# Last maxima of attention turned ahead of an output projection; routing: expert mask in two additions, places of the last eight tiles in one set

## The chip, the cores and the metric

The kernel runs on one core of a Trainium2 chip. A core has five engines that run side by side and wait for each other through semaphores: PE (TensorE, matrix products; its weight loads are listed apart as PEld), DVE (VectorE), ACT (ScalarE), POOL (GpSimd) and SP (SyncE, which here only issues transfers). The metric is the time of one execution on the device in microseconds (us), as the median of several executions.

## What is computed

Eight batches of 256 tokens with 512 features go through a cross attention and then through a mixture of 32 experts, each with a residual. Cut to what matters here:

```python
x = x + xattn(layernorm(x), ctx, ctx, Wq, Wk, Wv, Wfc, bfc)   # 32 heads of 16, 8 groups of keys and values
x = x + ffn(layernorm(x))

def ffn(x):                                  # 2048 tokens
    logits = x @ gate_w.T                    # 32 experts
    rw = softmax(logits)
    _, sel = top_k(sigmoid(logits), 4)       # four experts per token
    w = take_along_axis(rw, sel) ; w = w / w.sum(-1)
    large = sum over e of (silu(x @ Wg[e]) * (x @ Wu[e]) * w_e) @ Wd[e]
    small = the same with the 16 small experts, expert sel // 2
    return large + 0.05 * small
```

## The kernel before, in words

The program has three stages, `attention`, `route` and `experts`, each a block of its own: all engines finish a block before any begins the next. Nothing reorders instructions. On each engine they run in the order in which they are written, and each helper writes its own `wait_ge` ahead of what it issues.

**Attention** goes through the batches b = 0 to 7 and in each through 16 steps j, two heads a step. The softmax needs the row maxima before the exponentials. So the scores are made twice: `scores_for_max` (L710) for the maxima, eight steps ahead, and `scores` (L724) once more, with the negated maximum brought in as two extra rows of the product's operand `qst`. Four steps (eight heads) make a chunk of maxima, and a chunk takes this way: DVE's `row_max` (L519) writes `mx`; PE's `transpose_max` (L746) turns it into the PSUM tile `turn`; DVE's `split_max` (L527, L529) writes `nm`; SP's `stack_max` (L222) moves it into `qst` with four transfers; and `scores` of the first step of the chunk waits for these (`m_ready`). Chunk 31 is the last of batch 7: it is turned at step 9 and needed at step 12. The exponentials are ACT's (L398), the products with the values PE's `values` (L740), whose result ACT copies to `xo` (L382) before PE turns it back (`transpose_values`, L753), and DVE's `weigh` (L539, L542) divides. `turn` is shared by all these transposes, so `transpose_max` at step 9 also waits for `weigh(b, 0)` (`ovt_empty`). The output projection of the batch before, `project_out(b - 1, t, cs)` (L768), is put between these steps in parts: for t = 0 part 0 at step 7, part 1 at step 8, parts 2 and 3 at step 9.

**Routing** takes 16 tiles of 128 tokens in four groups (GT = 4, NG = 4). For a group, `largest(g)` on DVE finds the four best experts of each token, writes `oh` (for each of the four choices a row of 32 with a one at the chosen expert), and sums the four rows to `mask`. PE's `places(g)` counts with `mask` how many tokens stand ahead of a token in its expert (`pos_ps`, `tab_ps`). `rows(g)` on DVE multiplies `oh` with these counts (`pr`, L1348), sums over the experts (`placef`, L1350), and makes the place and the row in its tile from it (`place`, `ri`, `rf`, L1351 to L1353). `weights(g)` on DVE (L1340 to L1342) needs ACT's exponentials `e4` (L1158) and releases POOL's four instructions of that group (L1116 to L1124). PE's `turn_oh(g)` (L1245) transposes `oh`, ACT's `oh_evac(g)` copies the result to `ohT` (L1154), and when all four are there PE makes from `ohT` where each token's expert begins (L1294); DVE adds it to `jf` and gets `qf` (L1415). ACT's `rows(g)` turns `rf` into one-hot rows `rown` for tiles 0 to 9 (L1165, L1168), `numbers(t)` does so for tiles 10 to 15 (L1149) from DVE's `ohr` (L1412). DVE's `ohq` (L1417) and `rown` meet in 64 products on PE (L1301), four a tile, from which DVE writes the tables `tok` and `dst` (L1421 to L1426). With them the experts begin.

**Experts** gather the tokens of a tile by `tok`, multiply them with the expert's weights on PE, and add the results to the output by `dst`.

The lines that the change and the steps below touch are in these functions:

Of the kernel before, what the change touches and what calls it, by code (L numbers as in the profile page):

```python
# [5 lines left out]
ALU = mybir.AluOpType  # L6
ACT = mybir.ActivationFunctionType
AX = mybir.AxisListType
F32 = mybir.dt.float32
# [5 lines left out]
P = 128  # L15
# [29 lines left out]
def attention(nc, x_in, ctx_in, wq, wk, wv, wfc, bfc, xs, ident, new, out, xd, kept, xd_stored, gw, gate_w,  # L45
# [4 lines left out]
    with ExitStack() as ctx:  # L50
# [100 lines left out]
        def chunk_at(b, j):  # L151

            return b * NC + j // CH + 1
# [498 lines left out]
        def _(pe):  # L652
# [91 lines left out]
            def transpose_max(n):  # L744
                pe.wait_ge(max_done, (n + 1) * 2 * CH)
                pe.transpose(turn[:, 0:P], mx[n % 2][:, :], ident[:, :]).then_inc(mt_full, 1)  # L746
# [25 lines left out]
            def side_items(b, j):  # L772
# [72 lines left out]
                    if b:  # L845
                        project_out(b - 1, 0, (1,))
                if j == 9:
                    if b:
                        project_out(b - 1, 0, (2, 3))
                    pe.wait_ge(ovt_empty, b * C + 1)  # L850
                    transpose_max(chunk_at(b, j))
                if j == 11 and b < NB - 2:
                    if b:
                        pe.wait_ge(fc_empty, (b - 1) * TT + 1)
                    else:
                        pe.wait_ge(qp_empty, q_counts(b + 2, 0) + 1)
                    project_q(b + 2, 1, (0, 1, 2))
# [133 lines left out]
def route(nc, gw, gw_loaded, xs, ident, new, xd, out, tabs, wts, W, w_loaded, kept, xd_stored):  # L991
# [5 lines left out]
    with ExitStack() as ctx:  # L997
# [28 lines left out]
        number, minus = sb("number", [P, NT], F32), sb("minus", [P, NT], F32)  # L1026
        away = [sb(f"away{i}", [P, K_, P], F16) for i in range(2)]
        oh = sb("oh", [P, NT, K_, E_], F32)
        pr = sb("pr", [P, GT, K_, E_], F32)
        m1, m2 = sb("m1", [P, GT, E_], F32), sb("m2", [P, GT, E_], F32)  # L1030
        mask = sb("mask", [P, NT, E_], BF16)
        upper = sb("upper", [P, P], BF16)
        ones = sb("ones", [P, P], BF16)
# [38 lines left out]
        def of(g):  # L1072

            return slice(g * GT, (g + 1) * GT)
# [53 lines left out]
        def _(act):  # L1128
# [23 lines left out]
            def oh_evac(g):  # L1152
                act.wait_ge(ohT_full, g + 1)
                act.copy(ohT[:, of(g), :], xt_ps[g % 2][:, :].rearrange("p (t n) -> p t n", t=GT)).then_inc(ohT_ready, 1)  # L1154

            def exponentials(g):
                act.wait_ge(d4_ready, g + 1)
                act.activation(e4[:, of(g), :], d4[:, of(g), :], ACT.Exp).then_inc(e4_ready, 1)  # L1158
# [36 lines left out]
            oh_evac(1)  # L1195
            oh_evac(2)
            exponentials(NG - 1)
            rows(1)
            oh_evac(NG - 1)
            rows(2)  # L1200

            act.wait_ge(w_ready, NG)
# [103 lines left out]
        def _(dve):  # L1306
            made = [0]

            def done(ins):

                made[0] += 1
                ins.then_inc(step, 1)
                dve.wait_ge(step, made[0])

            def largest(g):
# [14 lines left out]
                                       idf[:, of(g), :].rearrange("p t k -> p (t k)").unsqueeze(2)  # L1330
                                       .broadcast_to([P, GT * K_, E_]), ALU.is_equal).then_inc(oh_ready, 1))
                dve.wait_ge(oh_ready, g + 1)
                dve.tensor_tensor(m1[:, :, :], oh[:, of(g), 0, :], oh[:, of(g), 1, :], ALU.add)
                done(dve.tensor_tensor(m2[:, :, :], oh[:, of(g), 2, :], oh[:, of(g), 3, :], ALU.add))
                dve.tensor_tensor(mask[:, of(g), :], m1[:, :, :], m2[:, :, :], ALU.add).then_inc(mask_ready, 1)

            def weights(g):

# [3 lines left out]
                dve.tensor_tensor(w4[:, of(g), :], e4[:, of(g), :], r4[:, of(g), :].broadcast_to([P, GT, K_]),  # L1342
                                  ALU.mult).then_inc(w4_ready, 1)

            def rows(g):

                dve.wait_ge(pos_full, g + 1)
                done(dve.tensor_tensor(pr[:, :, :, :], oh[:, of(g), :, :],  # L1348
                                       pos_of(g).unsqueeze(2).broadcast_to([P, GT, K_, E_]), ALU.mult))
                done(dve.tensor_reduce(placef[:, of(g), :], pr[:, :, :, :], AX.X, ALU.add))  # L1350
                done(dve.tensor_copy(place[:, of(g), :], placef[:, of(g), :]))  # L1351
                done(dve.tensor_scalar(ri[:, of(g), :], place[:, of(g), :], P - 1, None, ALU.bitwise_and))
                dve.tensor_scalar(rf[:, of(g), :], ri[:, of(g), :], -1.0, None, ALU.mult).then_inc(rf_ready, 1)  # L1353

            dve.memset(eps[:, :], EPS)
            for t in range(LATE, NT):
# [37 lines left out]
            done(dve.tensor_reduce(end[:, :], end_x[:, :], AX.X, ALU.add))  # L1394
            dve.tensor_scalar(past[:, :], iota_s[0:E_, :], end[:, :], None, ALU.is_ge).then_inc(ends_ready, 1)
            weights(NG - 1)
            rows(NG - 2)
            rows(NG - 1)

            done(dve.tensor_scalar(ji[:, :, :], place[:, :, :], 7, None, ALU.arith_shift_right))  # L1400
            done(dve.tensor_copy(jf[:, :, :], ji[:, :, :]))
# [379 lines left out]
```

## Time and profile before

| | us |
|---|---|
| median of 3 executions (lowest, highest) | 1033.66 (1032.88, 1033.78) |
| the profiled execution, its own time | 1033.05 |
| its span, first to last instruction | 1031.3 |
| PE busy in the span | 972.6 (94%) |
| DVE, ACT, POOL busy | 552.0, 313.3, 300.0 |
| mean granted clock of TensorE | 0.979 |

The span is divided by the blocks: attention to 395, routing to 446, experts from there. A row of the timeline gives the start in us from the span's start, the duration, the engine, the line and what is written from what, how many instructions are merged in it, and in brackets how long the engine had been idle before and what ended that. Matrix products with 32-bit operands show twice as many matmul records as the code writes. Of a merged row the duration is that of the whole run of instructions.

### The profile page before, as it was taken

The page shows a single profiled execution, that of the slowest core. Times are in us where ns is not written, and L with a number is a line of the kernel's source. Part 1 is how long each engine was busy: PE and PEld are TensorE (multiplying, and loading weights), DVE is VectorE, ACT ScalarE, POOL GpSimd, SP SyncE. Part 2 cuts the span into 40 slices and gives each one's busy share as a digit, 9 for nine tenths or more (in the row PEclk, how much of TensorE's full clock was granted, in tenths as well). Part 3 has the DMA queues.
Part 4 walks back from the last instruction along what each step waited for, and adds up shares of the span by engine and source line. Part 5 has one row for each costly group of instructions (what it writes and reads, how often), then busy time and mean ns, then how long its engine had stood idle before and what let it go on. Part 6 is the DMA issues. An engine that isn't in the chain of part 4 may idle for free.

```text
span 1031.3 us, 18909 instructions
## 1 busy us (share of the span) xinstructions
PE 972.6 (94%) x5188; PEld 624.0 (61%) x5189; DVE 552.0 (54%) x1390; ACT 313.3 (30%) x632; POOL 300.0 (29%) x397
## 2 busy tenths in 40 slices
PE   8789999999999898379999999999999999999995
PEld 7556666676666445256666666666666666666663
DVE  5577777777767726953444444344444434444441
ACT  2245455555545554821111111111111111111111
POOL 3011101010110001323434344443434444343433
PEclk9999999999999999679999999999999999999999
DMA  6163144241323017347897998989888898889654
GB/s 225 37 169 79 59 102 103 74 105 53 89 72 90 25 42 264 155 102 187 220 247 186 250 266 220 256 220 247 220 207 223 232 242 252 223 217 259 125 111 83
DMA packets 102683, 168.51 MB, mean 163 GB/s; under 512 B 15536, under 2 KB 65840, under 8 KB 98288
## 3 DMA queue, kind: packets, MB, share of 16 engines
q1 hardware_dynamic: 36624, 103.11, 31.8%
q0 software_dynamic: 17872, 43.58, 22.2%
q10 hardware_dynamic: 48144, 21.25, 7.6%
q8 instruction: 27, 0.44, 0.2%
q14 instruction: 16, 0.13, 0.0%
HBM read 101.56 MB, written 29.36 MB: 127 GB/s over the span
## 4 chain that ended last, share of the span: by engine, by line
PE 54%; DMA 1%; ACTq 0%; issue 0%; DVE 0%; POOL 0%; ACT 0%; DVEq 0%; POOLq 0%
PE y_ps L1692 19%; PE g_ps L1675 16%; PE u_ps L1675 16%; PE at_ps L1684 2%; DMA out_x<-yb,yidx 0%; ACTq L1554 0%; DMA xg<-xd,tok 0%; DMA stage<-xb 0%; DVE xb L1616 0%; POOL out_x L1528 0%; POOL xg L1514 0%; ACT yb L1565 0%; DVE xT L1623 0%; DVEq L1598 0%; DVE wn L1600 0%
## 5 line engine op out<-in xcount | busy, mean ns | idle before, releaser
L1692 PE MATMUL y_ps<-W,aT 128*128 x468 | 213.7, 592 | 0.2 <-DVE aT L1594 0.2
L1528 POOL DMA_INDIRECT out_x<-yb,yidx x78 | 124.9, 1602 | 251.9 <-ACT yb L1565 153.3
L519 DVE TENSOR_REDUCE mx<-s 128x2 f32<-128x512 f32 x256 | 163.4, 682 | 60.4 <-PE s L710 59.7
L1675 PE MATMUL g_ps<-W,xT 128*128 x624 | 182.6, 436 | 1.2 <-ACT xT L1575 1.2
L398 ACT ACTIVATE pt<-stp 128x512 f32<-128x512 f32 x256 | 139.1, 596 | 146.2 <-PE stp L724 145.5
L1675 PE MATMUL u_ps<-W,xT 128*128 x624 | 180.8, 433 | 0.0
L1675 PEld LDWEIGHTS u_ps<-W,xT 128*128 128x128 f32 x624 | 118.8, 190 | 49.6 <-issue 0.4
L1692 PEld LDWEIGHTS y_ps<-W,aT 128*128 128x128 f32 x468 | 88.8, 190 | 87.3 <-issue 75.1
L1675 PEld LDWEIGHTS g_ps<-W,xT 128*128 128x128 f32 x624 | 113.2, 191 | 38.9 <-issue 2.2
L1559 ACT ACTIVATE sg<-g_ps 128x320 f32<-128x320 f32 x78 | 34.1, 437 | 295.1 <-PE u_ps L1675 292.0
L1594 DVE COPY aT<-at_ps 128x384 f32<-128x384 f32 x78 | 43.5, 558 | 137.3 <-PE at_ps L1684 136.7
L1565 ACT COPY yb<-y_ps 128x512 f32<-128x512 f32 x78 | 45.7, 586 | 195.6 <-DMA out_x<-yb,yidx 122.9
L1628 DVE SCALAR_TENSOR_TENSOR a<-u_ps,wt,sg 128x192 f32<-128x192 f32 x78 | 32.5, 417 | 131.2 <-ACT sg L1559 131.2
L1514 POOL DMA_INDIRECT xg<-xd,gidx x79 | 79.7, 1009 | 64.8 <-POOL gidx L1510 63.0
L710 PE MATMUL s<-kst,qst 96*128 96x256 bf16 x512 | 81.5, 274 | 11.4 <-DVE mx L519 10.5
L1616 DVE STREAM_TRANSPOSE xb<-xg 128x512 f32<-128x512 f32 x80 | 87.2, 1090 | 0.0
L724 PE MATMUL stp<-qst,kst 98*128 98x256 bf16 x512 | 78.2, 275 | 4.6 <-DMA qst<-nm 4.5
L710 PEld LDWEIGHTS s<-kst,qst 96*128 96x128 bf16 x512 | 43.6, 97 | 52.4 <-DVE mx L519 25.9
L740 PE MATMUL ov<-pt,vx 128*32 128x256 f32 x1024 | 69.4, 389 | 1.9 <-ACT xo L382 1.9
L724 PEld LDWEIGHTS stp<-qst,kst 98*128 98x128 bf16 x512 | 49.1, 98 | 18.5 <-DMA qst<-nm 5.7
L1684 PEld LDWEIGHTS at_ps<-ident,a 128*128 128x128 f32 x234 | 30.3, 141 | 44.7 <-issue 42.1
L679 PE MATMUL side<-xnT,Wq 128*128 128x256 f32 x224 | 54.9, 385 | 0.0
(211 smaller groups left out, 896.2 us busy)
## 6 DMA issues: line engine op xcount, KB each, us to landing
W<-in_wts SPq DMA_DIRECT2D x32, 1280.0 KB
W<-in_wts SPq DMA_DIRECT2D x32, 768.0 KB
stage<-xb ACTq DMA_DIRECT2D x320, 64.0 KB
qst<-q SPq DMA_DIRECT2D x42, 256.0 KB, 5.0
xs<-in_x SPq DMA_DIRECT2D x8, 512.0 KB, 3.4
ctxT<-in_ctx SPq DMA_DIRECT2D x8, 512.0 KB, 4.1
out_x<-xs SPq DMA_DIRECT2D x16, 256.0 KB, 2.2
kst<-k SPq DMA_DIRECT2D x48, 64.0 KB, 2.1
```

What stands on the lines that cost most here:

```text
L398: act.activation(pt[g % 2][:, 2 * (j % 2) + r, :, :], stp[n % STP][:, :, :], ACT.Exp, scale=DH ** -0.5).then_inc(exp_done, 1)
L519: dve.tensor_reduce(mx[j // CH % 2][:, h:2 * G:G], s1[r][:, :, :], AX.X, ALU.max)\
L679: m = pe.matmul(side[:, k * S:(k + 1) * S], Wq[:, c, (2 * n + k) * P:(2 * n + k + 1) * P], xnT[:, c, :], start=(c == 0), stop=(c == C - 1))
L710: m = pe.matmul(s1[r][:, t, :], qst[b % 2][0:ROWS_QK, head(j, r), t * P:(t + 1) * P], kst[b % 2][0:ROWS_QK, head(j, r) // C, :], start=Tru ...
L724: m = pe.matmul(stp[n % STP][:, t, :], kst[b % 2][0:ROWS_ST, head(j, r) // C, t * P:(t + 1) * P], qst[b % 2][0:ROWS_ST, head(j, r), :], st ...
L740: m = pe.matmul(ov[c * VW:(c + 1) * VW, g % 2, :], vx[b % 2][:, t, g % 2 * C + c, :], pt[(b * G + g) % 2][:, c, t, :], start=(t == 0), sto ...
L1514: pool.indirect_dma_start(xg[p][:, :], None, xd[:, :], bass.IndirectOffsetOnAxis(rows, 0))\
L1528: pool.indirect_dma_start(out[:, :], bass.IndirectOffsetOnAxis(yidx[p][:, :], 0), yb[p][:, :], None, compute_op=ALU.add).then_inc(y_added, ...
L1616: dve.transpose(xb[p][:, :], xg[p][:, 0:D].rearrange("t (c q j) -> t j c q", c=C, j=QB)).then_inc(turned, 1)
L1675: m = pe.matmul(ps_[p][:, 0:IW], xT[p][:, c, :], W[:, bass.ds(buf, 1), (2 * c + g) * IW:(2 * c + g + 1) * IW] .rearrange("p a f -> p (a f) ...
L1684: m = pe.transpose(at_ps[:, c, :], a[p][:, c * P:(c + 1) * P], ident[:, :])
L1692: m = pe.matmul(y_ps[:, :], aT[p][:, c, :], W[:, bass.ds(buf, 1), GW + c * D:GW + (c + 1) * D].rearrange("p a d -> p (a d)"), start=(c == ...
```

## The change

Three things are changed.

In the last batch (b = 7) PE's `transpose_max` of step 9 stands ahead of `project_out(6, 0, (2, 3))`; in the other batches the order is as it was.

In routing, `mask` is made by two additions a group: one adds choices 0 and 1 to choices 2 and 3 (`m12`, 256 elements a partition), one adds the two halves. The DVE step `rows` takes a number of groups: for groups 2 and 3 the two multiplications stand behind each other and the reduction and the three small steps run once over eight tiles; `rf_ready` rises by 2 behind the last. Groups 0 and 1 are as before.

On ACT, `oh_evac(3)` stands ahead of `rows(1)`.

```diff
                 if j == 9:
-                    if b:
+                    if 0 < b < NB - 1:
                         project_out(b - 1, 0, (2, 3))
                     pe.wait_ge(ovt_empty, b * C + 1)
                     transpose_max(chunk_at(b, j))
+                    if b == NB - 1:
+                        project_out(b - 1, 0, (2, 3))
...
-        pr = sb("pr", [P, GT, K_, E_], F32)
-        m1, m2 = sb("m1", [P, GT, E_], F32), sb("m2", [P, GT, E_], F32)
+        pr = sb("pr", [P, 2 * GT, K_, E_], F32)
+        m12 = sb("m12", [P, GT, 2, E_], F32)
...
             exponentials(NG - 1)
+            oh_evac(NG - 1)
             rows(1)
-            oh_evac(NG - 1)
             rows(2)
...
-                dve.tensor_tensor(m1[:, :, :], oh[:, of(g), 0, :], oh[:, of(g), 1, :], ALU.add)
-                done(dve.tensor_tensor(m2[:, :, :], oh[:, of(g), 2, :], oh[:, of(g), 3, :], ALU.add))
-                dve.tensor_tensor(mask[:, of(g), :], m1[:, :, :], m2[:, :, :], ALU.add).then_inc(mask_ready, 1)
+                done(dve.tensor_tensor(m12[:, :, :, :], oh[:, of(g), 0:2, :], oh[:, of(g), 2:4, :], ALU.add))
+                dve.tensor_tensor(mask[:, of(g), :], m12[:, :, 0, :], m12[:, :, 1, :], ALU.add).then_inc(mask_ready, 1)
...
-            def rows(g):
-
-                dve.wait_ge(pos_full, g + 1)
-                done(dve.tensor_tensor(pr[:, :, :, :], oh[:, of(g), :, :],
-                                       pos_of(g).unsqueeze(2).broadcast_to([P, GT, K_, E_]), ALU.mult))
-                done(dve.tensor_reduce(placef[:, of(g), :], pr[:, :, :, :], AX.X, ALU.add))
-                done(dve.tensor_copy(place[:, of(g), :], placef[:, of(g), :]))
-                done(dve.tensor_scalar(ri[:, of(g), :], place[:, of(g), :], P - 1, None, ALU.bitwise_and))
-                dve.tensor_scalar(rf[:, of(g), :], ri[:, of(g), :], -1.0, None, ALU.mult).then_inc(rf_ready, 1)
+            def rows(g, n=1):
+
+                ts = slice(g * GT, (g + n) * GT)
+                for i in range(n):
+                    dve.wait_ge(pos_full, g + i + 1)
+                    m = dve.tensor_tensor(pr[:, i * GT:(i + 1) * GT, :, :], oh[:, of(g + i), :, :],
+                                          pos_of(g + i).unsqueeze(2).broadcast_to([P, GT, K_, E_]), ALU.mult)
+                done(m)
+                done(dve.tensor_reduce(placef[:, ts, :], pr[:, 0:n * GT, :, :], AX.X, ALU.add))
+                done(dve.tensor_copy(place[:, ts, :], placef[:, ts, :]))
+                done(dve.tensor_scalar(ri[:, ts, :], place[:, ts, :], P - 1, None, ALU.bitwise_and))
+                dve.tensor_scalar(rf[:, ts, :], ri[:, ts, :], -1.0, None, ALU.mult).then_inc(rf_ready, n)
...
-            rows(NG - 2)
-            rows(NG - 1)
+            rows(NG - 2, 2)
```

On PE, steps 9 to 12 of batch 7 stood like this before (`stp` is a bank of scores, `side` the bank of the projection, `turn` that of the transposes):

```order
L740 MATMUL ov<-pt,vx 32x256 x8
L724 MATMUL stp<-qst,kst 128x256 x4
L768 MATMUL side<-Wfc,oT 128x512 x2
L746 MATMUL turn<-ident,mx 128x128
L724 MATMUL stp<-qst,kst 128x256 x4
```

and now:

```order
L740 MATMUL ov<-pt,vx 32x256 x8
L724 MATMUL stp<-qst,kst 128x256 x4
L746 MATMUL turn<-ident,mx 128x128
L768 MATMUL side<-Wfc,oT 128x512 x2
L724 MATMUL stp<-qst,kst 128x256 x4
```

The transpose of the maxima has moved ahead of the two products of the projection; nothing else has moved on PE.

On ACT, between the fourth tile of `rows(0)` and the tiles of `rows(1)`, there stood before (`ohT` is the copy of the turned `oh`, `e` the exponentials, `away` and `rown` one tile of `rows`):

```order
L1154 CAST ohT<-r_xt 128x512 x2
L1158 ACTIVATE e<-d 128x16
L1165 ACTIVATE away<-iota_r,rf 128x128 x4
L1168 ACTIVATE rown<-away,number,minus 128x512
```

and now:

```order
L1156 CAST ohT<-r_xt 128x512 x2
L1160 ACTIVATE e<-d 128x16
L1156 CAST ohT<-r_xt 128x512
L1167 ACTIVATE away<-iota_r,rf 128x128 x4
L1170 ACTIVATE rown<-away,number,minus 128x512
```

The fourth copy, which stood behind four tiles of `rows(1)`, is now ahead of them.

On DVE, `rows` of groups 2 and 3 stood like this before:

```order
L1348 TENSOR_TENSOR pr<-oh,pos_ps 128x512
L1350 TENSOR_REDUCE placef<-pr 128x16
L1351 CAST place<-placef 128x16
L1352 TENSOR_SCALAR ri<-place 128x16
L1353 TENSOR_SCALAR rf<-ri 128x16
L1348 TENSOR_TENSOR pr<-oh,tab_ps 128x512
L1350 TENSOR_REDUCE placef<-pr 128x16
L1351 CAST place<-placef 128x16
L1352 TENSOR_SCALAR ri<-place 128x16
L1353 TENSOR_SCALAR rf<-ri 128x16
```

and now:

```order
L1351 TENSOR_TENSOR pr<-oh,pos_ps 128x512
L1351 TENSOR_TENSOR pr<-oh,tab_ps 128x512
L1354 TENSOR_REDUCE placef<-pr 128x32
L1355 CAST place<-placef 128x32
L1356 TENSOR_SCALAR ri<-place 128x32
L1357 TENSOR_SCALAR rf<-ri 128x32
```

Ten instructions have become six, with four of them over twice the elements.

## Rows read from the trace of the kernel before

**Rows 1.** Windows of two stages: us, busy time by engine (instructions), granted clock, DMA share, GB/s

```profile
425.00:450.00 25.00, 12.71 (x101) 9.22 (x101) 19.29 (x56) 18.09 (x41) 4.63 (x7) 0.58 0.11 23
475.00:500.00 25.00, 25.00 (x90) 15.80 (x89) 10.85 (x30) 3.66 (x7) 9.54 (x15) 1.00 0.95 262
```

**Rows 2.** Timeline of the last batch's steps 8 to 14: start, duration, engine, line

```profile
365.65 0.42 DVE L542 TENSOR_TENSOR o<-turn,rec 128x256 f32<-128x256 f32 x1
...
367.46 1.88 PE L768 MATMUL side<-Wfc,oT 128*128 128x512 f32 x4
...
369.18 0.27 PE L746 MATMUL turn<-ident,mx 128*128 128x128 f32 x1
...
369.49 0.28 DVE L527 TENSOR_SCALAR nm<-turn 16x128 bf16<-16x128 f32 x1 [3.42 <-PE turn L746]
...
371.74 1.09 ACT L398 ACTIVATE pt<-stp 128x512 f32<-128x512 f32 x2 [0.88 <-PE stp L724]
...
373.86 0.61 PE L724 MATMUL stp<-qst,kst 98*128 98x256 bf16 x4 [1.94 <-DMA qst<-nm]
374.35 1.08 ACT L398 ACTIVATE pt<-stp 128x512 f32<-128x512 f32 x2 [1.53 <-PE stp L724]
...
374.40 1.93 PE L740 MATMUL ov<-pt,vx 128*32 128x256 f32 x16
...
377.88 0.59 ACT L382 COPY xo<-ov 128x512 f32<-128x512 f32 x1
...
378.52 1.07 PE L740 MATMUL ov<-pt,vx 128*32 128x256 f32 x16 [0.45 <-ACT xo L382]
```

**Rows 3.** Windows of 2 us, columns as in rows 1

```profile
376.00:378.00 2.00, 2.00 (x12) 0.87 (x8) 0.00 (x0) 1.09 (x3) 0.00 (x0) 0.54 0.00 0
...
394.00:396.00 2.00, 0.59 (x6) 0.62 (x7) 1.61 (x9) 0.00 (x0) 0.58 (x4) 1.00 0.35 131
```

**Rows 4.** Timeline of the fourth group's mask on DVE

```profile
421.05 0.29 DVE L1333 TENSOR_TENSOR m<-oh 128x128 f32<-128x128 f32 x1
...
421.58 0.29 DVE L1335 TENSOR_TENSOR mask<-m 128x128 bf16<-128x128 f32 x1
```

**Rows 5.** Timeline of the places of groups 2 and 3, DVE and POOL

```profile
426.15 0.68 DVE L1348 TENSOR_TENSOR pr<-oh,pos_ps 128x512 f32<-128x512 f32 x1
...
427.50 0.45 POOL L1121 TENSOR_TENSOR wa<-wx 128x128 f32<-128x128 f32 x1
427.59 0.40 DVE L1351 CAST place<-placef 128x16 int32<-128x16 f32 x1
...
428.44 0.47 POOL L1124 TENSOR_TENSOR wrow<-wa,wb 128x128 f32<-128x128 f32 x1
428.51 0.68 DVE L1348 TENSOR_TENSOR pr<-oh,tab_ps 128x512 f32<-128x512 f32 x1
...
429.95 0.17 DVE L1351 CAST place<-placef 128x16 int32<-128x16 f32 x1
...
430.45 0.19 DVE L1400 TENSOR_SCALAR ji<-place 128x64 int32<-128x64 int32 x1
```

**Rows 6.** Timeline of the rest of routing, by engine

```profile
425.12 0.87 PE L1245 MATMUL r_xt<-ident,oh 128*128 128x128 f32 x4 [0.43 <-ACT ohT L1154]
...
425.35 0.23 ACT L1158 ACTIVATE e<-d 128x16 f32<-128x16 f32 x1
425.66 0.15 DVE L1340 TENSOR_REDUCE s<-e 128x4 f32<-128x16 f32 x1
...
433.53 0.56 ACT L1154 CAST ohT<-r_xt 128x512 bf16<-128x512 f32 x1
...
435.83 0.22 DVE L1415 TENSOR_TENSOR qf<-r_lg,jf 128x64 f32<-128x64 f32 x1
...
436.79 7.51 PE L1301 MATMUL tab_ps<-ohq,rown 128*128 128x96 f16 x64 [2.05 <-DVE ohq L1417]
...
438.04 3.77 ACT L1149 ACTIVATE rown<-ohr,number 128x512 f16<-128x512 f16 x6
```

## The prediction

> **What bounds the kernel now.** I read the windows of the stages first. In the experts PE is busy in every microsecond and DVE in 10.85 of 25, while in the second half of routing PE is busy for only half of the time and DVE for 19.29 of 25 [rows 1]. So three questions come in order: what does the tail of attention wait for, what sets the end of routing, and does the experts' stage pass an earlier start on? The last is quick. The stage begins when all engines have left routing, and then PE runs without a gap, so a start that is so much earlier ends so much earlier.
>
> In attention I looked in the timeline of the last batch for places where PE waits. There is one long wait: 1.94 us before the scores of step 12, ended by the transfers of chunk 31 into `qst` [rows 2]. Before batch 7 the steps still hold scores for later maxima and projections for later batches; here nothing is left to fill the gap. ACT waits 1.53 us behind it for the same scores [rows 2]. So the path goes through chunk 31: transpose on PE at 369.18, split on DVE at 369.49, transfers, scores at 373.86, exponentials at 374.35 [rows 2].
>
> In routing DVE has hardly a pause in its second half [rows 1], and at the end the 64 products on PE wait for its `ohq` [rows 6]. What DVE saves there counts, as long as nothing else has to be waited for.
>
> **The transpose ahead of the projection.** PE runs the two products of `project_out(6, 0, (2, 3))` from 367.46 and the transpose at 369.18 [rows 2]. Turned round, the transpose can begin at 367.46, that is 1.72 us earlier, if what it waits for is there: `weigh(7, 0)` ended at 365.65 + 0.42 = 366.07 [rows 2], and the last row maximum came before it on the same engine. Behind it nothing is in the way: DVE had stood idle for 3.42 us before its split [rows 2], and SP has nothing to do but wait for this split. From transpose to scores it was 373.86 - 369.18 = 4.68 us; kept, the scores of step 12 can begin at 367.46 + 4.68 = 372.14. PE's own work up to there is the same in either order, so it arrives at 373.86 - 1.94 = 371.92 as before, and 0.22 us of the wait remain.
>
> What is late next is ACT: the exponentials of step 11 end at 371.74 + 1.09 = 372.83 [rows 2], and those of step 12 begin behind them and not at 374.35, a gain of 1.52. On PE there is a second gain, from the clock. The products with the values at 374.40 took 1.93 us, the same ones at 378.52 took 1.07 [rows 2]: after the wait the granted clock was 0.54 in 376 to 378 [rows 3], the lower of the two levels (1.2 GHz against 2.4). With 0.22 us of waiting I expect no fall. Then, from rows 2 alone: values of step 12 from 372.9 to 373.9 (1.07), scores of step 13 at 373.9, exponentials 0.49 later as at 373.86 and 374.35, so 374.39 to 375.47 (1.08), copy `xo` to 376.06 (0.59), values of step 14 at 376.1. Before, these began at 378.52. That is **2.4 us**, of which 1.5 come from the transfers and 0.9 from the clock, and everything behind it (PE at full clock, its next steps the same) shifts with it.
>
> The projection itself ends some 0.3 us later. It is waited for by DVE's `add_out(6, 0)`, then by SP's store of that tile; DVE stands idle for several microseconds in those steps, so I take nothing for that.
>
> **The mask.** The first of the three additions begins at 421.05, the last at 421.58 [rows 4], 0.53 us later. An addition of 128 elements takes 0.29 [rows 4], a multiplication of 512 takes 0.68 [rows 5]: 1.02 ns an element, so one addition of 256 takes about 0.42 (an estimate between these two rows), with the wait behind it 0.45. The gain is 0.08 us a group; the bounds are a loss of 0.05 (two full durations, 0.58) and a gain of 0.24 (256 elements at the price of 128). On the path it brings nothing, however: the reduction of `weights(3)` at 425.66 needs the exponentials of that group, which ACT ends at 425.35 + 0.23 = 425.58 [rows 6], and ACT comes to them from four tiles of `rows(0)` that no DVE step holds up. So the three groups on the path save 0.24 us and DVE waits just as long at `weights(3)`. I take 0, with 0.1 either way.
>
> **The places of eight tiles in one set.** From the first multiplication at 426.15 to `ji` at 430.45 it took 4.30 us [rows 5]: 2.36 for the first set, 1.94 for the second. In the second set multiplication and reduction together take 429.95 - 428.51 = 1.44, so 0.72 each with its wait, and the three small steps take 430.45 - 429.95 = 0.50 [rows 5]. The new set: a first multiplication (0.68 at most, since nothing waits between the two), a second (0.72), a reduction of 1024 elements (0.72 and 512 more at 1.02 ns: 1.24), and the three small steps over 32 elements (0.54): 3.18 us. The gain is **1.1 us**; the bounds are 0.8, if the small steps cost what they cost in the first set, and 1.6, if the reduction costs no more than now.
>
> The first set was 0.42 us longer than the second because its small steps were slow: the cast took 0.40 at 427.59 while POOL added from 427.50 to 427.95, and 0.17 at 429.95 with POOL done [rows 5]. Both ended together (427.99 against 427.95). The Trainium skill, SBUF — State Buffer, section "Who interferes with whom", says that a cast in a two-port mode and a GpSimd instruction exclude each other, the later one standing still until the earlier is done. The trace agrees with that here (0.40 against 0.17); by that rule the new cast is slowed only until POOL's last addition is over. In rows: the new cast comes at 426.15 + 2.64 = 428.79, POOL's last addition ends at 428.44 + 0.47 = 428.91 [rows 5], so at most 0.12 is lost, which is within the 1.1.
>
> **The copy on ACT.** The last `ohT` copy (0.56 us) stood at 433.53 [rows 6]; the bases follow it on PE within a microsecond, and `qf`, which DVE reaches only behind all `ohr`, began at 435.83. With DVE 1.1 us earlier `qf` would come at 434.73, close behind these bases; with the copy moved they are there long before. So this part brings nothing by itself, and takes away what would be next. Its price: the transposes that it copies end on PE at 425.12 + 0.87 = 425.99, and ACT is free at 425.58 [rows 6]. ACT waits there about 0.5 us, and queued behind are four tiles of `rows(1)`, two of `rows(2)`, the transfer of the weights and `numbers`, which ended at 438.04 + 3.77 = 441.81 [rows 6] and will end at about 442.3. PE needs the last of them for the last of 16 tiles: 436.79 + 7.51 - 0.47 = 443.83 [rows 6], 1.1 earlier now, 442.7. The margin is 0.4 us, so the wait is hidden, though ACT is then close to being the bound.
>
> **The sum.** 2.4 + 0 + 1.1 + 0 = 3.5 us. The profiled execution took 1033.05, 1.75 more than its span of 1031.3; that part is untouched, so it becomes 1029.55. It lies 0.6 below the median of 1033.66. I take the 3.5 us from the median: 1030.16, so **1030.2**.
>
> **Rivals.** *The clock does not count.* PE was busy for only 0.59 of the 2 us from 394 to 396, too, and the granted clock was 1.00 [rows 3], so a wait of more than 1.4 us does not always bring it down, and in the timed executions it may have stayed up at step 12. The Trainium skill, TensorE: Matmul & The Clock Gate, section "Part 1: The HAM clock gate (the "warmup" mystery)", says that the point of the change is not tied to the kernel's start and differs between executions. Rows 2 and 3, with one fall and one stay, agree. By rows alone: before, values at 374.40 would take 1.07, scores at 375.4, exponentials 375.9 to 377.0, copy to 377.5, values at 377.6; after, 376.1 as above. Attention gains 1.5, the sum is 2.6, the time 1031.1. Chance 0.20.
>
> *The wait stays.* If the transpose is held at `ovt_empty` or the transfers at SP, attention gains nothing: 1033.66 - 1.1 = 1032.6. Against it stand the 366.07 and the 3.42 us of idle DVE. Chance 0.07.
>
> *ACT takes routing's gain.* If its wait at the moved copy is 1.5 us or more, `numbers` ends too late and the 1.1 us go: 1031.3. Chance 0.10.
>
> *Slower: the same wait grows.* The moved copy holds `rows(1)`, `rows(2)` and `numbers` behind it. Each microsecond of waiting above 0.9 (0.5 expected, 0.4 of margin) ends routing one later; from 0.9 + 3.5 = 4.4 us the kernel loses. If the copy could not run before its old time, it would wait 433.53 - 425.58 = 7.95, which gives 1033.66 - 3.5 + 7.05 = 1037.2. For it: the transposes stand on PE behind the counts and the third group's transposes. Against: they did end at 425.99. Chance 0.04.
>
> *More.* Routing's end and the first experts run at a low clock, 0.58 in 425 to 450 [rows 1]; another phase of the clock could give back as much as at step 12, 0.9: 1029.3. Chance 0.04.
>
> **How the numbers follow.** My forecast has 0.55, the five others 0.20, 0.07, 0.10, 0.04 and 0.04. Low is the last case with the scatter of the runs before, 0.4: 1028.9. High takes the clock rival and ACT's together, a gain of 1.5: 1032.2. About 0.11 lies above, a little below. A measurement tells 0.2% (2.1 us) from no change. Faster by more: 0.55 + 0.20 + 0.10 + 0.04, less 0.04 for the second and third together, 0.85; same 0.07 + 0.04 = 0.11; slower 0.04.
>
> **What would show it.** Right: the transpose of chunk 31 directly behind the scores of step 9, under 0.5 us of waiting at step 12, the values there at 1.07 us and a granted clock of 1.00; routing 1.1 us shorter, the six steps of the new set in 3.2 us; `weights(3)` no earlier against ACT's exponentials; the ACT wait at the fourth copy near 0.5 us, and `ohq` still pacing PE's 64 products. Wrong: a wait before step 12 that is as long, a clock that falls elsewhere in the tail, products on PE that wait for `rown`.

## The result, and the profile after

The changed kernel took 1031.57 us in the median of 11 executions (1028.15 to 1033.20), the kernel before on the same chip 1033.78 (1031.89 to 1035.85): 2.2 us less. The ratio estimated from all runs is 0.9964 with a 95% interval of 0.9952 to 0.9977; it is not the quotient of the two medians, which is 0.9979. A second comparison, on another chip, gave 1030.38 (10 executions) against 1033.23 (18), ratio 0.9963 (0.9945 to 0.9981), 2.85 us less. So the change is a gain. By the medians it is smaller than the 3.5 us of the sum, but the intervals (2.4 to 5.0 us, and 2.0 to 5.7) hold 3.5 as well: the times alone do not show that anything is missing. The profiled execution of after took 1028.99, with a span of 1027.2. The executions of one kernel differ by 4 us and more, so below the lengths of stages are compared, in the traces, and the times only say what is left of them.

The span became 4.1 us shorter. By stages, each from one event to the next in the two traces:

| stage (us) | before | after | difference | predicted |
|---|---|---|---|---|
| start to the values of step 8, batch 7 (code unchanged) | 366.01 | 365.09 | -0.92 | 0 |
| values of step 8 to routing's first transpose (below: the tail of attention) | 29.40 | 26.80 | -2.60 | -2.4 |
| routing, to the first transpose of the experts | 50.70 | 49.54 | -1.16 | -1.1 |
| the experts' first two tiles | 21.82 | 22.38 | +0.56 | 0 |
| the rest | 563.4 | 563.4 | 0 | 0 |

The last batch, in the timeline of after (start, duration, engine, line), where rows 2 show it before:

```profile
366.54 0.28 PE L746 MATMUL turn<-ident,mx 128*128 128x128 f32 x1
...
366.65 1.88 PE L768 MATMUL side<-Wfc,oT 128*128 128x512 f32 x4
...
366.85 0.28 DVE L527 TENSOR_SCALAR nm<-turn 16x128 bf16<-16x128 f32 x1 [1.70 <-PE turn L746]
...
370.82 2.06 ACT L398 ACTIVATE pt<-stp 128x512 f32<-128x512 f32 x4 [0.88 <-PE stp L724]
...
371.22 0.64 PE L724 MATMUL stp<-qst,kst 98*128 98x256 bf16 x4 [0.22 <-DMA qst<-nm]
...
371.95 1.07 PE L740 MATMUL ov<-pt,vx 128*32 128x256 f32 x16
...
375.00 1.07 PE L740 MATMUL ov<-pt,vx 128*32 128x256 f32 x16 [0.57 <-ACT xo L382]
```

The transpose is ahead of the projection, and the scores wait 0.22 us for the transfers where they waited 1.94. ACT now runs the exponentials of steps 11 and 12 without a pause (one row of four, 2.06 us), so it is ACT that is late next. The values of step 12 take 1.07 us, not 1.93. The windows of after, columns as in rows 1, show the clock there at 1.00 where rows 3 have 0.54, and in the second half of routing at half level throughout:

```profile
374.00:376.00 2.00, 1.39 (x18) 0.53 (x18) 0.00 (x0) 1.94 (x4) 0.00 (x0) 1.00 0.00 0
...
421.00:446.00 25.00, 13.23 (x102) 9.51 (x103) 18.64 (x54) 18.68 (x42) 4.84 (x7) 0.50 0.14 27
475.00:500.00 25.00, 25.00 (x87) 15.03 (x86) 9.70 (x26) 3.51 (x7) 10.22 (x14) 1.00 0.94 246
```

Routing in the timeline of after, against rows 4 to 6:

```profile
417.35 0.42 DVE L1335 TENSOR_TENSOR m<-oh 128x256 f32<-128x256 f32 x1
417.81 0.29 DVE L1336 TENSOR_TENSOR mask<-m 128x128 bf16<-128x128 f32 x1
...
421.59 1.09 PE L1247 MATMUL r_xt<-ident,oh 128*128 128x128 f32 x4 [0.66 <-ACT ohT L1156]
...
421.82 0.23 ACT L1160 ACTIVATE e<-d 128x16 f32<-128x16 f32 x1
422.08 0.17 DVE L1341 TENSOR_REDUCE s<-e 128x4 f32<-128x16 f32 x1
...
422.59 0.68 DVE L1351 TENSOR_TENSOR pr<-oh,pos_ps 128x512 f32<-128x512 f32 x1
422.71 0.59 ACT L1156 CAST ohT<-r_xt 128x512 bf16<-128x512 f32 x1 [0.66 <-PE r_xt L1247]
...
423.19 0.68 DVE L1351 TENSOR_TENSOR pr<-oh,tab_ps 128x512 f32<-128x512 f32 x1
...
423.91 1.22 DVE L1354 TENSOR_REDUCE placef<-pr 128x32 f32<-128x1024 f32 x1
...
424.89 0.45 POOL L1126 TENSOR_TENSOR wrow<-wa,wb 128x128 f32<-128x128 f32 x1
425.16 0.22 DVE L1355 CAST place<-placef 128x32 int32<-128x32 f32 x1
...
425.79 0.19 DVE L1403 TENSOR_SCALAR ji<-place 128x64 int32<-128x64 int32 x1
...
432.12 7.50 PE L1303 MATMUL tab_ps<-ohq,rown 128*128 128x96 f16 x64 [8.18 <-DVE ohq L1420]
...
435.29 3.77 ACT L1151 ACTIVATE rown<-ohr,number 128x512 f16<-128x512 f16 x6
...
439.12 0.29 PEld L1303 LDWEIGHTS tab_ps<-ohq,rown 128*128 128x128 f16 x4 [0.18 <-ACT rown L1151]
```

From the first multiplication to `ji` it is 425.79 - 422.59 = 3.20 us (4.30 before, 3.18 predicted). The first two additions became one of 0.42 us, but the reduction `s` (422.08) begins right behind ACT's exponentials, which end at 422.05: what the masks save, DVE waits there. ACT waits 0.66 us at the copy, and its last `rown` ends at 439.06. The weight load of PE's last tile begins at 439.12, so at most 0.06 us of margin is left. The 64 products still go at the pace of `ohq`, 7.50 us for 64 as before (7.51).

Then the experts. The first tile's products on PE, in the timeline of before:

```profile
452.30 4.03 PE L1675 MATMUL g_ps<-W,xT 128*128 x8 [1.20 <-ACT xT L1575]
456.13 2.43 PE L1675 MATMUL u_ps<-W,xT 128*128 x8
460.64 0.55 PE L1684 MATMUL at_ps<-ident,a 128*128 128x128 f32 x3 [2.08 <-DVE a L1630]
```

And in that of after:

```profile
447.77 4.63 PE L1678 MATMUL g_ps<-W,xT 128*128 x8 [0.87 <-ACT xT L1578]
452.19 3.06 PE L1678 MATMUL u_ps<-W,xT 128*128 x8
...
456.49 0.55 PE L1687 MATMUL at_ps<-ident,a 128*128 128x128 f32 x3 [1.24 <-DVE a L1633]
```

The same 16 products took 6.26 us from first to last before and 7.48 after, since the clock came back later in the tile. Some of that is hidden in the wait for `a` behind them, which shrank from 2.08 to 1.24.

### The profile page after: what moved, and what is told of

It reads as the page before. It is cut to its first block, busy times and chain, and to the rows that moved or that the text cites. A ratio compares the mean times of both kernels' runs of the same rounds, so it can differ in the third digit from the quotient of the medians.

```text
span 1027.2 us, 18902 instructions
## 1 busy us (share of the span) xinstructions
PE 973.1 (95%) x5188; PEld 624.8 (61%) x5189; DVE 551.2 (54%) x1382; ACT 313.3 (31%) x632; POOL 299.5 (29%) x397
## 4 chain that ended last, share of the span: by engine, by line
PE 55%; DMA 1%; issue 0%; ACTq 0%; ACT 0%; POOL 0%; DVE 0%; POOLq 0%
PE y_ps L1695 19%; PE g_ps L1678 17%; PE u_ps L1678 16%; PE at_ps L1687 2%; DMA out_x<-yb,yidx 0%; DMA xg<-xd,tok 0%; ACTq L1557 0%; POOL out_x L1531 0%; PE xt_ps L1663 0%; ACT yb L1568 0%; ACT xT L1578 0%; ACT sg L1562 0%; DVE a L1631 0%; DVE a L1633 0%; POOLq L1539 0%
```

## The experiments

My theory was the sum: 1.5 us of transfers and 0.9 of clock in attention, 1.1 us in routing, nothing from the mask and the copy. The rivals were that the clock does not count, that ACT takes routing's gain, and that part of the gain is given back behind routing.

**The turn alone.** Before, with the order of after on PE in batch 7.

```diff
-                    if b:
+                    if 0 < b < NB - 1:
                         project_out(b - 1, 0, (2, 3))
                     pe.wait_ge(ovt_empty, b * C + 1)
                     transpose_max(chunk_at(b, j))
+                    if b == NB - 1:
+                        project_out(b - 1, 0, (2, 3))
```

> The kernel before with the transpose of chunk 31 ahead of the projection in batch 7, and nothing else of the change. Measured in the trace from the values of step 8 of batch 7 to the first transpose of routing: 29.40 us in the kernel before, 26.80 in the changed one. My theory: the whole gain of attention is this part, so 26.8 here, and routing (first transpose to the first transposes of the experts) stays at 50.7; time 2.6 us under the kernel before, or 1.5 to 1.7 where the clock had not fallen there. Rival (the two parts lean on each other, the shorter tail only shifting a wait into routing): 26.8 in attention but routing longer than 51.2.

Measured: 1032.0 us (12 executions) against 1033.95 (29), ratio 0.9977 (0.996 to 0.9993). The tail of attention took 26.80 us, as in after, and routing 50.69, as in before. So all of the 2.6 us in attention belong to this part. In the medians 1.95 of them reach the time; the interval goes from 0.7 to 4.1.

**Routing alone.** After, with the order of before on PE.

```diff
-                    if 0 < b < NB - 1:
+                    if b:
                         project_out(b - 1, 0, (2, 3))
                     pe.wait_ge(ovt_empty, b * C + 1)
                     transpose_max(chunk_at(b, j))
-                    if b == NB - 1:
-                        project_out(b - 1, 0, (2, 3))
```

> The kernel before with the three changes in routing (mask in two additions, one set for eight tiles, the copy on ACT moved) and PE's order in attention as before. My theory: attention stays at 29.4 us (with the fall of the clock) or 28.5 (without), routing falls from 50.70 to 49.5, all of it between the fourth group's weights and the step behind the places (4.79 us before, 3.7 here); time about 1.1 us under the kernel before. Rival (ACT takes the gain): routing above 50.2, with products on PE that wait for the one-hot rows.

Measured: 1033.32 us (12 executions), ratio 1.0001 (0.9988 to 1.0015). Routing took 49.55 us, so its gain of 1.15 stands in the trace, and the time doesn't show it: the interval leaves room for 1.2 us at most, which just holds it. The tail took 29.32, with the clock fallen as in before. Timeline of this kernel:

```profile
371.69 0.61 PE L724 MATMUL stp<-qst,kst 98*128 98x256 bf16 x4 [1.95 <-DMA qst<-nm]
...
372.23 1.84 PE L740 MATMUL ov<-pt,vx 128*32 128x256 f32 x16
```

**The gap filled.** Before, with 14 identity transposes on PE ahead of the scores of step 12 of batch 7, into a bank that is not read any more. It changes nothing of the transfers and gives PE work while it waits.

```diff
                 for j in range(J):
+                    if b == NB - 1 and j == 12:
+                        for _ in range(14):
+                            pe.transpose(s1[0][:, 0, 0:P], ident[:, :], ident[:, :])
                     scores(b, j)
```

> The kernel before with 14 transposes of the identity put on PE ahead of the scores of step 12 in batch 7, into a bank that nothing reads any more: about 1.5 us of work inside the wait of 1.94. The chunk's transpose and its transfers come no earlier. My theory: of the gain of 2.6 us in attention about 0.9 is the clock alone. So here PE still waits until the transfers land, but the values of step 12 take 1.07 us and not 1.93, and values of step 8 to routing takes 28.4 to 28.6 where the kernel before has 29.40. Rival (the clock was no part, all of the gain is the earlier transfers): 29.3 to 29.5, with the values still at 1.9 or with the time lost again behind them.

Measured: 1032.92 us (12 executions), ratio 0.9997 (0.9983 to 1.0011). The tail took 28.33 us. The scores still wait for the transfers, but the values behind them take 1.07. Timeline:

```profile
371.45 1.69 PE L938 MATMUL s<-ident 128*128 128x128 f32 x14
...
373.56 0.61 PE L724 MATMUL stp<-qst,kst 98*128 98x256 bf16 x4 [0.41 <-DMA qst<-nm]
...
374.10 1.07 PE L740 MATMUL ov<-pt,vx 128*32 128x256 f32 x16
```

29.40 - 28.33 = 1.07 us is what the fallen clock cost in the profile of before, and 28.33 - 26.80 = 1.53 what the transfers did. That the transposes kept the clock up is not shown by this run: the kernel before, run once more below, kept it without them.

**The copy in its old place.** After, with `oh_evac(NG - 1)` behind `rows(1)` again.

```diff
             exponentials(NG - 1)
-            oh_evac(NG - 1)
             rows(1)
+            oh_evac(NG - 1)
             rows(2)
```

> The changed kernel with ACT's fourth copy back behind the four tiles of the second group. My theory: the copy then ends about 8 us later, the bases follow within a microsecond, and the product with them becomes what the last sum on DVE waits for: 0.1 to 0.4 us of idle time on DVE ahead of it, so routing takes 49.7 to 50.0 us where the changed kernel has 49.54. Rival (the move brings nothing, there is slack either way): no idle time there and 49.5. Second rival (the moved copy's wait on ACT costs more than it brings): under 49.4.

Measured, in one execution: 1031.03 us, routing 50.75. 1.11 of that lie between routing's first transpose and its first maximum (8.08 us against 6.97), where only this execution's clock fell, in code that is the same. Windows of this kernel:

```profile
394.00:396.00 2.00, 1.76 (x10) 1.40 (x9) 0.68 (x4) 1.74 (x5) 1.12 (x6) 0.65 1.01 270
396.00:398.00 2.00, 2.00 (x13) 1.59 (x16) 2.00 (x5) 1.22 (x3) 0.00 (x0) 0.50 0.96 338
```

Without it routing is 49.64, 0.1 longer than after's. From `ji` to `qf`, where the late copy was to be felt, it took 5.45 us against 5.38. So moving the copy is worth 0.07 us, less than the 0.1 to 0.4 expected: `qf` would otherwise have come just behind its bases.

**The mask alone.** Before, with the two additions.

```diff
-                dve.tensor_tensor(m1[:, :, :], oh[:, of(g), 0, :], oh[:, of(g), 1, :], ALU.add)
-                done(dve.tensor_tensor(m2[:, :, :], oh[:, of(g), 2, :], oh[:, of(g), 3, :], ALU.add))
-                dve.tensor_tensor(mask[:, of(g), :], m1[:, :, :], m2[:, :, :], ALU.add).then_inc(mask_ready, 1)
+                done(dve.tensor_tensor(m12[:, :, :, :], oh[:, of(g), 0:2, :], oh[:, of(g), 2:4, :], ALU.add))
+                dve.tensor_tensor(mask[:, of(g), :], m12[:, :, 0, :], m12[:, :, 1, :], ALU.add).then_inc(mask_ready, 1)
```

> The kernel before with the mask in two additions and nothing else. My theory: each of the groups saves 0.08 us on DVE, and the three that lie on the path give the 0.24 back where the last group's weights wait for ACT's exponentials. So from the fourth group's first maximum search to the counts 3.46 us (3.54 before), from the counts to the last group's weights 3.6 us (3.37 before), and routing 50.7 as before. Rival (the saving reaches the end of routing): 3.37 between counts and weights and routing 50.45.

Measured, in one execution: 1035.56 us, routing 50.65 against 50.70. From the fourth group's maxima to `up` (the step behind the weights of group 2) it got 0.07 shorter (3.54 to 3.47), and from `up` to the sum of `weights(3)` 0.17 longer (3.37 to 3.54). The mask's gain is swallowed by the wait for ACT. The tail of attention took 30.67 us here, with the clock at or near half level from 376 to 384 (0.63, 0.50, 0.50 and 0.66 in windows of 2 us), in code that this kernel shares with before.

**The exponentials earlier.** After, with ACT's exponentials of group 3 ahead of its second and third copy, so that DVE need not wait for them.

```diff
+            exponentials(NG - 1)
             oh_evac(1)
             oh_evac(2)
-            exponentials(NG - 1)
             oh_evac(NG - 1)
```

> The changed kernel with ACT's exponentials of the last group moved ahead of the copies of the second and third group, so that they are ready about a microsecond earlier. My theory: DVE then does not wait for them, counts to weights falls from 3.56 to 3.37 us; but ACT's last one-hot rows come no earlier, and they had a margin of only 0.1 us, so PE's last products wait for them and routing ends at 49.4 to 49.5 (49.54 in the changed kernel). Rival (DVE alone sets the end): 49.35. Rival (the exponentials were not what DVE waited for): 3.56 and 49.54.

Measured, in one execution: 1032.65 us. The wait is gone (`up` to the sum 3.37), and routing took 49.63 all the same. The products now wait for ACT. Timeline:

```profile
424.44 0.15 DVE L1341 TENSOR_REDUCE s<-e 128x4 f32<-128x16 f32 x1
...
425.35 0.58 ACT L1156 CAST ohT<-r_xt 128x512 bf16<-128x512 f32 x1 [0.78 <-PE r_xt L1247]
...
434.47 7.78 PE L1303 MATMUL tab_ps<-ohq,rown 128*128 128x96 f16 x64 [7.89 <-DVE ohq L1420]
...
441.13 0.29 PEld L1303 LDWEIGHTS tab_ps<-ohq,rown 128*128 128x128 f16 x4 [0.31 <-ACT rown L1151]
```

7.78 us instead of 7.50, and before the last tiles the weights wait 0.3 us for `rown`. ACT also waits a little longer at the fourth copy, 0.78 us for 0.66. So the margin on ACT, at most 0.06 in after, was used up as soon as DVE became 0.2 us faster, and routing came out 0.1 above the 49.4 to 49.5 expected.

**With one tile of rows ahead of the copy.** The kernel above, with the first tile of `rows(1)` put where ACT waited.

```diff
...
             oh_evac(2)
+            rows(1, 0, 1)
             oh_evac(NG - 1)
-            rows(1)
+            rows(1, 1, GT)
             rows(2)
```

> As the run with the early exponentials, and one tile of the second group's one-hot rows on ACT ahead of the fourth copy, so that ACT has work while PE still transposes for that copy. My theory: the 0.66 us that ACT waited there are filled, its last one-hot rows come 0.6 us earlier, and DVE sets the end again: routing 49.35. Rival (ACT's margin was no limit): the same time as the run with the early exponentials alone.

Measured, in one execution: 1030.99 us, routing 49.36, the 64 products 7.51. Here the 0.18 us that DVE no longer waits reach the end of routing (49.54 in after).

**All together, with fillers.** The kernel above, with 12 identity transposes ahead of a score of the first batch and 12 at the end of attention, and more of those that stand at the experts' start (`keep_clock(19)` for 16, and 4 behind the first tile's transposes): wherever the profiles showed a fall after a wait of PE.

```diff
+                if j == ENTRY - 1:
+                    for _ in range(12):
+                        pe.transpose(stp[2][:, 1, 0:P], ident[:, :], ident[:, :])
                 scores_for_max(0, j)
...
+            for _ in range(12):
+                pe.transpose(s1[0][:, 0, 0:P], ident[:, :], ident[:, :])
...
-            keep_clock(16)
+            keep_clock(19)
             transpose_x0()
+            keep_clock_g(4)
```

> The run before this one with transposes of the identity put into three waits of PE where a fall of the clock was seen to follow: 12 ahead of the sixth step of maxima in the first batch (a wait of 2.02 us), 12 at the end of attention (1.85 us), and in the experts 3 more ahead of the first tile and 4 behind its transpose. Theory: after the first wait the projections of batch 1 ran 5.30 us with the clock down and 3.62 where it had not fallen, so 1.7 us are saved in most executions; at the end of attention the clock fell in one of six profiles and cost 1.1; in the experts the first two tiles lose up to 1.7. Time 1.5 to 3.5 us under the changed kernel, and a narrower spread. Rival (the clock does not heed such work, or falls elsewhere): same time as the changed kernel, and the granted clock at half level again between 32 and 38 us.

Measured: 1029.78 us (6 executions) against 1033.4 (10), ratio 0.9966 (0.9953 to 0.9978). Routing 49.38. The profile shows no fall at 32 to 38 any more, and falls at 42 to 46, 62 to 66 and 455 to 459 instead. To see whether it is better than after, both were timed on one chip.

> The changed kernel itself, timed beside the next run on one chip. The traces give 2.6 us in attention where the clock fell before and 1.5 to 1.7 where it did not, 1.16 in routing, and 0.2 to 0.6 given back in the first two tiles of the experts where the clock is still down: 2.5 to 3.5 us under the kernel before, with a spread of some 4 us as in its first runs. Rival (the gain of routing is lost in the experts on the whole): 1.5 to 2.5.

> The kernel with the early exponentials, the tile ahead of the copy and the filled waits, timed beside the changed kernel on one chip. In its first runs it had 1029.78 us with a spread of 1.3 us. Theory: the filled wait of the first batch removes the fall of the clock that every profile but one showed there, worth 1.7 us, and routing's two steps on ACT 0.2: 1.4 to 2 us under the changed kernel. Rival (the earlier difference was one between chips): within 0.5 us of it.

Measured: after 1030.38 us (10 executions), with fillers 1029.47 (9), before 1033.23 (18); ratios to before 0.9963 (0.9945 to 0.9981) and 0.9963 (0.9946 to 0.9979). The medians differ by 0.9 us, less than the 1.4 to 2 expected, and the two can't be told apart by these runs. The second profile with fillers shows no fall of the clock at all ahead of routing. Routing took 49.53 and 49.36, the tail 26.81 and 26.80.

**Before and the turn alone once more.** The profiles so far hinted that the experts' first tiles are slower behind a shorter routing. Two more runs of kernels with the long routing were to show whether that is chance.

> The kernel before once more, for its first two tiles of the experts (from the first of the 16 transposes there to the transposes of the second tile's gated rows): 21.82 us in its profile, 21.97 and 22.14 in two runs with its routing, but 22.05 to 23.42 in seven profiles with the shorter routing. Theory (chance: where the clock falls there differs from execution to execution): anything from 21.8 to 23.5. Rival (a shorter routing makes these tiles slower): 21.8 to 22.2. Attention's tail 29.4, or 28.3 without a fall of the clock; routing 50.7.

> The run with only the transpose moved once more, for the same stretch. Theory (chance): 21.8 to 23.5. Rival (a shorter routing makes these tiles slower): 21.8 to 22.2. Attention's tail 26.8, routing 50.7.

Measured, in one execution each: 1032.39 and 1031.83 us; tails 28.32 and 26.81, routing 50.68 and 50.65, the first two tiles 21.89 in both. The first of them also settles the split in attention: it is the kernel before with the same wait of 1.94 us, and its clock did not fall. Its timeline:

```profile
374.15 0.61 PE L724 MATMUL stp<-qst,kst 98*128 98x256 bf16 x4 [1.94 <-DMA qst<-nm]
...
374.69 1.07 PE L740 MATMUL ov<-pt,vx 128*32 128x256 f32 x16
```

Its windows:

```profile
372.00:374.00 2.00, 0.21 (x2) 0.00 (x0) 0.49 (x2) 1.08 (x2) 0.00 (x0) 1.00 0.02 3
374.00:376.00 2.00, 1.85 (x23) 1.01 (x24) 0.00 (x0) 1.08 (x2) 0.00 (x0) 1.00 0.70 262
```

28.32 us without a fall, 29.40 with one, in one and the same kernel. The first two tiles of the experts over all 14 profiles, from their first transpose to that of the second tile's activations:

| routing | profiles | us |
|---|---|---|
| as before (50.6 to 50.7 us) | before, turn alone, gap filled, mask alone, before again, turn again | 21.82, 21.97, 22.14, 21.57, 21.89, 21.89 |
| 50.75, only its second half as in after | copy late | 22.35 |
| as after, or shorter | after, routing alone, exponentials early, with one tile, after again | 22.38, 22.05, 23.42, 22.34, 23.30 |
| shorter, and seven more transposes in these two tiles | with fillers, fillers again | 23.31, 23.29 |

The means of the first and the third line are 21.88 and 22.70: 0.8 us more, where routing gained 1.1. The fillers are kept apart because their edit lies in this very stretch. In all six of the first line the first 8 products take 3.92 to 4.11 us, and the clock is back at about their end (2.32 to 2.55 for the second 8). In after, routing alone, copy late and with one tile it rises only in the second 8 (4.63 for the first, as in after above). In the other four it is up before them (2.42 us), PE is done early, waits 3.67 to 3.84 us for `a`, and the clock falls in that wait. The timeline of one of these, after again (`sg` is ACT's SiLU, `xb` a turned tile, `stage` its transfer, which ACT issues):

```profile
450.53 2.42 PE L1678 MATMUL g_ps<-W,xT 128*128 x8 [1.18 <-ACT xT L1578]
451.54 5.40 ACTq L1557 DMA_DIRECT2D stage<-xb  x8
...
452.78 2.32 PE L1678 MATMUL u_ps<-W,xT 128*128 x8
...
453.31 1.09 DVE L1619 STREAM_TRANSPOSE xb<-xg 128x512 f32<-128x512 f32 x1
...
456.99 0.44 ACT L1562 ACTIVATE sg<-g_ps 128x320 f32<-128x320 f32 x1 [7.03 <-issue]
...
457.25 1.07 DVE L1619 STREAM_TRANSPOSE xb<-xg 128x512 f32<-128x512 f32 x1
458.25 0.37 DVE L1631 SCALAR_TENSOR_TENSOR a<-u_ps,wt,sg 128x192 f32<-128x192 f32 x1
...
458.94 0.90 PE L1687 MATMUL at_ps<-ident,a 128*128 128x128 f32 x3 [3.84 <-DVE a L1633]
...
459.63 3.46 PE L1678 MATMUL g_ps<-W,xT 128*128 x8
```

PE has made `u_ps` at 455.10, but ACT issues the transfers of tiles 1 and 2 (till 456.94) ahead of the SiLU, and DVE turns one more tile ahead of `a`. So a faster clock here buys nothing for the first tile, and after the longer wait the second tile's first products run at half level: 3.46 us for what took 2.34 in before. That a shorter routing makes these tiles slower is likely from two groups that barely overlap (22.14 and 22.05), but it is not shown: no run held the point at which the clock rises and changed the length, and copy late, whose routing was as long as before's, has 22.35. Why the clock rises when it does stays open. Giving ACT the SiLU first, or filling this wait, was not tried.

## Why the prediction was right or wrong

**The transpose ahead of the projection**: the mechanism was right at each place that it named. The wait left at step 12 was 0.22 us, as forecast, ACT was late next, and the values of steps 12 and 14 came at 371.95 and 375.00 where the prediction, shifted by the 0.92 us by which the code ahead ran faster, has 371.98 and 375.18. The stage gained 2.60 us, 2.4 were predicted; the transfers gave 1.53 (predicted 1.5) and the clock 1.07 (predicted 0.9). The step that missed is the clock's part as one certain size. With the gap open and nothing put into it, three profiles (before, routing alone, mask alone) show the fall and one (before again) does not; against the 28.33 us of the run with the gap filled it cost 1.07, 0.99, 2.34 and nothing. Of the nine profiles with the new order none shows a fall in the tail (26.80 or 26.81 us). The mean of the four costs is 1.1; that it lies near the 0.9 is luck, as the sum was read from one fall. The rival "the clock does not count" describes the execution without one to 0.02 us (28.32 to 26.80, 1.52), so forecast and rival are both true, each of some executions. Rows 2 and 3 are of one execution and could not show that it differs between executions; before and before again, the same kernel with the same wait, do.

**The mask**: right, 0. DVE saves 0.07 to 0.08 us a group, and waits 0.19 us longer between `up` and the sum of `weights(3)`; taking that wait away gave 0.18 us, and only with ACT's rows moved as well.

**The places in one set**: right, 3.20 us against 3.18, though two terms were off against each other: from its start to that of the next the first multiplication took 0.60 us (0.68 at most, by the sum), and the small steps took 0.63 (0.54). The cast lost little, as estimated (at most 0.12 us): it took 0.22 us for 32 elements and ended at 425.38, POOL's addition at 425.34. That agrees with the rule of the Trainium skill, SBUF — State Buffer, section "Who interferes with whom", that was weighed there.

**The copy on ACT**: 0 as predicted (0.07 with the copy moved back), but its price was sized too low. ACT waited 0.66 us, not 0.5, and the margin that was left is at most 0.06, where the prediction's 0.4 was meant to remain behind the wait. The rival "ACT takes routing's gain" was nearer than its chance of 0.10 says: 0.2 us more from DVE brought it about in part.

**What failed is the step that passes the gains on**: "a start that is so much earlier ends so much earlier". It was read from the window of 475 to 500 [rows 1], where PE has no gap. The stage's beginning, from 446 to 468, did not enter it; there PE waits 2.08 us for `a`, the clock is at half level for a part of it, and the two tiles took 0.56 us longer in after. In this pair of profiles half of routing's gain was lost there; that the shorter routing brings this about is likely from all the profiles (0.8 us between the means), but not shown. An estimate from the profiles: the tail's mean with the gap open is 29.43 us (four), with the new order 26.80, so 2.6; routing 1.1; less 0.8 makes 2.9 us. The medians gave 2.2 and 2.85, the ratios 3.7 and 3.8; these times can't tell 2.9 from 3.5. The rival "more" had the right place, the clock at the experts' first tiles, with the wrong sign.

The forecast of 1030.2 us was 1.4 too low for the first comparison (1031.57), within its range (1028.9 to 1032.2), and 0.2 too low for the second, and faster by over 0.2% came out, by little in the medians (2.2 us, where 0.2% is 2.1).

## What to carry to other kernels

A gain at the end of one stage has to be followed into the first microseconds of the next, not only into its steady part: that is where other engines fill the pipe, and a start that comes earlier meets the same waits. Before a gain in the clock is added to a sum, count in how many executions the fall is there; the same wait of 1.9 us was followed by a fall in some and not in others. Where an engine is off the path, write down its margin after the change (here at most 0.06 us), since that is what the next improvement will run into.

## What was not expected of the hardware

The place at which the clock falls is not a property of the kernel. With the same code up to there, it fell at 32 to 38 us in after and not in the kernel with routing alone, behind waits of PE of 2.02 and 2.03 us. The projection of batch 1 in the timeline of after:

```profile
32.23 0.39 PE L710 MATMUL s<-kst,qst 96*128 96x256 bf16 x2 [2.02 <-DVE mx L519]
...
33.56 5.30 PE L679 MATMUL side<-xnT,Wq 128*128 128x256 f32 x16
```

And in that of routing alone:

```profile
32.29 0.39 PE L710 MATMUL s<-kst,qst 96*128 96x256 bf16 x2 [2.03 <-DVE mx L519]
...
33.62 3.62 PE L679 MATMUL side<-xnT,Wq 128*128 128x256 f32 x16
```

1.68 us for one fall. It also fell at 394 to 398 in one execution alone (1.11 us), and at 376 to 384, twice as long as in before, in another. This fits the Trainium skill, TensorE: Matmul & The Clock Gate, section "Part 1: The HAM clock gate (the "warmup" mystery)", by which the point of the change is not tied to the kernel's start and differs between executions. From the start to the values of step 8 in batch 7, code that no kernel but the one with fillers changes, the profiles have between 363.83 and 368.01 us (362.69 in one with fillers), more than the whole change is worth.
